# Query products of the next tile one per slot, its scores two slots later and last in their slot

## The edit

The eight query products of the next tile (`QUERY_AT`) stand in slots 4, 5, 5, 6, 6, 7, 7, 8 before, and in slots 4 to 11 after, one in each. The scores (`SCORE_AT`) stand in slots 10, 14 to 38 before, and in 12, 16 to 40 after; in its slot a score now comes behind the piece of `LATE_PE`. The four additions stand last in slots 4, 8, 12 and so on, before and after. The start of the search, its tail, the exponentials and the spreading of indices are defined from `SCORE_AT` and so stand two slots later; ScalarE's two copies of the spread `x` stand one slot later.

```diff
@@ -1200,8 +1200,8 @@
         LAG = 1
         X_AT = 1
         TURN_AT = 3
-        QUERY_AT = [4 + hh - hh // 2 for hh in range(PKH)]
-        SCORE_AT = [10 + 4 * hh for hh in range(PKH)]
+        QUERY_AT = [4 + hh for hh in range(PKH)]
+        SCORE_AT = [12 + 4 * hh for hh in range(PKH)]
         SEARCH_AT = SCORE_AT[0] + 1
         TAIL_AT = SEARCH_AT + 4 * PKH - 1
         EXP_AT = TAIL_AT + 6
@@ -1500,10 +1500,12 @@
                         spread_x(t, 3)
                     for _ in range(SPREAD_AT.count(s)):
                         next(found, None)
-                    for _ in range((s == TURN_AT) + QUERY_AT.count(s) + SCORE_AT.count(s)):
+                    for _ in range((s == TURN_AT) + QUERY_AT.count(s)):
                         next(ahead, None)
                     for _ in range(LATE_PE.count(s)):
                         next(later, None)
+                    for _ in range(SCORE_AT.count(s)):
+                        next(ahead, None)
                     late(t * SLOTS + s - LAG)
                 for _ in ahead:
                     pass
@@ -1600,8 +1602,8 @@
                 spread_x(t, 3)
                 for s in range(SLOTS):
                     diag(t, s)
-                    if t + 1 < TILES and s in (60, 61):
-                        spread_x(t + 1, s - 60)
+                    if t + 1 < TILES and s in (SPREAD_AT[2] + 3, SPREAD_AT[2] + 4):
+                        spread_x(t + 1, s - SPREAD_AT[2] - 3)
                     if t + 1 < TILES:
                         if s == TURN_AT:
                             turned(t + 1)
```

## The program it belongs to

```python
q = (x @ Wq + bq).reshape(-1, N_HEADS, D_KEYS)
q1, q2 = (q[..., :HALF], q[..., HALF:])
s1 = jnp.einsum('bhc,hnc->bhn', q1, keys[:, 0])
s2 = jnp.einsum('bhc,hnc->bhn', q2, keys[:, 1])
s1t, i1 = lax.top_k(s1, TOP_K)
s2t, i2 = lax.top_k(s2, TOP_K)
...
scores, best = lax.top_k(all_scores, TOP_K)
indices = jnp.take_along_axis(all_idx, best, axis=-1)
w_d = w_down[indices]
w_u = w_up[indices]
inner = jnp.einsum('bd,bhkd->bhk', x, w_d)
vals = jax.nn.relu(inner) * jax.nn.softmax(scores, axis=-1)
out = jnp.einsum('bhk,bhkd->bd', vals, w_u)
```

## Baseline

| what | before |
|---|---|
| time, median of 3 | 2705.99 us (2703.05 to 2706.26) |
| profiled execution | 2694.64 us, its span 2692.8 us |
| PE busy | 2282.1 us (85%) |
| PE weight load busy | 1289.8 us (48%) |
| DVE busy | 1455.4 us (54%) |
| ACT busy | 740.0 us (27%) |
| POOL busy | 1034.3 us (38%) |
| granted clock of TensorE, mean | 0.907 |

### Its profile

One profiled execution on the slowest core, in us unless ns is written; L12 is line 12 of the kernel. 1 busy time (PEld: TensorE's weight loads), 2 busy tenths in 40 slices (PEclk: granted clock), 3 DMA queues, 4 the chain that ended last, 5 costly groups with the idle time before them and its releaser, 6 DMA issues.

```text
span 2692.8 us, 29245 instructions
## 1 busy us (share of the span) xinstructions
PE 2282.1 (85%) x10140; PEld 1289.8 (48%) x10140; DVE 1455.4 (54%) x3903; ACT 740.0 (27%) x1837; POOL 1034.3 (38%) x886
## 2 busy tenths in 40 slices
PE   3999989998899999999999778777887778888543
PEld 2666656765444444444665554443444434444200
DVE  3765675545566500001335257676767777767674
ACT  1346231211110001000336223433334333333222
POOL 0056877770111100000000025565655656556675
PEclk9999999999899999999999888888989888888655
DMA  9934145559566530432013328888888888889898
GB/s 302 291 87 130 2 95 111 124 118 227 179 186 188 147 74 0 119 103 76 1 17 87 115 99 299 301 324 297 318 300 311 310 308 313 301 291 327 332 361 327
DMA packets 242913, 531.69 MB, mean 197 GB/s; under 512 B 103774, under 2 KB 105173, under 8 KB 238611
## 3 DMA queue, kind: packets, MB, share of 16 engines
q0 software_dynamic: 170032, 379.99, 43.5%
q1 hardware_dynamic: 64413, 144.24, 17.8%
q10 hardware_dynamic: 8330, 5.71, 0.7%
HBM read 493.10 MB, written 48.92 MB: 201 GB/s over the span
## 4 chain that ended last, share of the span: by engine, by line
PE 68%; DVE 16%; issue 6%; DMA 4%; another core or an unknown queue 2%; ACT 2%; POOL 1%; SPq 0%; POOLq 0%; DVEq 0%; ACTq 0%
PE bank L1107 13%; PE bank L1084 5%; PE bank L1421 5%; PE bank L940 4%; PE bank L951 4%; PE bank L1438 4%; PE bank L1429 4%; PE bank L1313 3%; PE bank L708 3%; PE bank L600 3%; PE bank L614 3%; PE bank L607 3%; PE bank L1094 2%; PE bank L640 2%
## 5 line engine op out<-in xcount | busy, mean ns | idle before, releaser
L1282 POOL DMA_INDIRECT qv<-in_L_ffn_rows,qv x162 | 162.4, 1003 | 817.5 <-DVE qv L1693 680.7
L1576 ACT ACTIVATE stage<-stage,qv 128x32 f32<-128x32 f32 x640 | 203.3, 320 | 481.9 <-issue 185.0
L309 POOL DMA_INDIRECT adj<-e_cnt,e_idx x80 | 166.8, 2085 | 213.7 <-issue 181.4
L1421 PEld LDWEIGHTS bank<-stage,big 128*128 128x128 f32 x1280 | 181.2, 211 | 106.1 <-issue 75.6
L1421 PE MATMUL bank<-stage,big 128*128 128x125 f32 x1280 | 194.0, 300 | 28.0 <-ACT stage L1543 26.3
L1282 POOL DMA_INDIRECT big<-in_L_ffn_rows,qv x160 | 163.4, 1021 | 133.3 <-PE bank L1438 86.8
L1282 POOL DMA_INDIRECT ring_more<-in_L_ffn_rows,qv x159 | 163.2, 1026 | 115.0 <-PE bank L1438 75.5
L309 POOL DMA_INDIRECT adj_b<-e_cnt,e_idx x80 | 164.2, 2052 | 45.1 <-issue 28.4
L1282 POOL DMA_INDIRECT h<-in_L_ffn_rows,qv x159 | 159.1, 1001 | 52.1 <-issue 43.9
L1107 PE MATMUL bank<-big,wreg 125*125 125x512 f32 x400 | 172.0, 592 | 0.0
L1107 PE MATMUL bank<-big,qv 125*125 125x512 f32 x400 | 171.8, 592 | 0.0
(11 more groups left out here) (248 smaller groups left out, 4152.6 us busy)
## 6 DMA issues: line engine op xcount, KB each, us to landing
wreg<-in_L_gnn_basis SPq DMA_DIRECT2D x30, 1024.0 KB
stage<-in_L_gnn_basis POOLq DMA_DIRECT2D x45, 512.0 KB, 4.9
big<-in_L_mix_W SPq DMA_DIRECT2D x4, 4096.0 KB
adj<-adj_b POOLq DMA_DIRECT2D x9, 1328.1 KB, 23.2
adj<-wreg SPq DMA_DIRECT2D x5, 2187.5 KB
adj_b<-wreg SPq DMA_DIRECT2D x5, 2187.5 KB
wreg<-adj SPq DMA_DIRECT2D x10, 1093.8 KB
qv<-adj SPq DMA_DIRECT2D x10, 1093.8 KB
```

The costliest lines, as they stand in the source:

```text
L309: nc.gpsimd.indirect_dma_start(out=(adj, adj_b)[g % 2], out_offset=bass.IndirectOffsetOnAxis(ap=e_idx[:, g:g + 1], axis=0), in_=e_cnt[:, g ...
L1282: nc.gpsimd.indirect_dma_start(out=ring[place(t, s)], out_offset=None, in_=a["L0_ffn_rows"], in_offset=bass.IndirectOffsetOnAxis(ap=slots_ ...
L1421: mm = nc.tensor.matmul(psum[F_BANKS[n % 2]][:, 0:P], w1_sb[:, k, 128 * n:128 * n + 128], y1_t[:, k, :], start=(k == 0), stop=(k == KC - 1))
L1576: nc.scalar.activation(wsel[:, s % DRING, :], mask, ACT.Relu, scale=inner[:, s:s + 1]).then_inc(p_diag, 1)
```

## On the chip

Slower: a run takes 1.1% more time than it did.

The kernel with the change takes 2735.11 us (median of 10 runs, 2720.98 to 2742.11) against 2705.57 us before (10 runs beside it): a ratio of 1.0106, 95% interval 1.0086 to 1.0126. It is slower.

A forecast was written before the change was run, and what follows sets the result against it. Additions in TensorE's program order were taken to hold back GpSimd's gathers. Per tile 2.8 to 1.4 us won minus 0.7 to 1.4 us lost, about 1 us, on nine tiles gave 9 us: 2697 us, range 2676 to 2719.

The forecast's parts named there:

- What bounds the kernel: the additions hold back the gathers.: After the query products begin, GpSimd's gathers wait for TensorE's additions to free buffers: 7.00 us, then 5.76 us.
- Four products, not seven, ahead of slot 8's additions win 2.8 us.: Slot 8: with one query product per slot, four stand ahead of the additions, which come about 2.8 us earlier.
- Slot 12's additions come 1.4 us earlier.: Slots 8 to 12: three products stand there, a 0.70 us score leaves, 1.30 us idle fills; additions about 1.4 us earlier.
- A score directly ahead of an addition costs 0.7 us, once or twice a tile.: Slots 12, 16 to 40: where TensorE waits anyway, a score now delays the addition some 0.7 us, once or twice a tile.
- The tail two slots later moves the index products and the spreads "but not their length".: End of the search: ending two slots later moves index products and spreads without changing their length; no cost given.
- About 1 us a tile won, 2697 us.: Per tile 2.8 to 1.4 us won, 0.7 to 1.4 us lost; about 1 us on nine tiles, 9 us.
- The way to the other side that I gave: Score delays up to slot 40, index products meeting the next tile: 13 us later, 2719 us; chance of slower 0.29.

The follow-up runs named there:

- The split: Changed kernel with the second index product in slot 57, behind slot 56's additions, and VectorE's copy of it four steps later: 2706.89 us, ratio 1.0014.
- Queries alone: Kernel before with only the query products one per slot in slots 4 to 11; scores, search and tail as before: 2712.02 us, ratio 1.0029.

## Review

### Why the prediction was wrong

The main cause of the slowdown is at the end of each tile, not where the queries are. The change defines the search's tail from the scores' slots, so TensorE's two index products (16 small matmul calls each, which bring the row numbers and their weights into the layout that the gathers and products need) moved from slots 52 and 53 to 54 and 55. Additions of gathered rows, which free the ring's buffers, stand last in slots 52 and 56. Before, the products stood on either side of those of slot 52; now both stand between them and those of slot 56. The interval up to slot 56 grew from 9.0 to 12.6 us and GpSimd's wait before the next tile's first gather from 3.2 to 7.2 us; over all the additions from slot 52 to slot 64 it waited 7.5 us a tile instead of 5.0 us. With only the second product moved back behind an addition (to slot 57) and everything else of the change left as it was, the kernel took 2706.89 us, a ratio of 1.0014 (0.9991 to 1.0037), where the change gave 1.0106 (1.0086 to 1.0126). With the change's tail alone in the old kernel the ratio was 1.0101, and with all of the change but its tail 1.0009.

Point by point:

- *What bounds the kernel: the additions hold back the gathers.* Right. In all five kernels with both products between two groups of additions GpSimd waited 6.8 to 7.5 us on average before a tile's first gather, in the other five 2.5 to 3.2 us.
- *Four products, not seven, ahead of slot 8's additions win 2.8 us.* Right: 10.8 us became 8.0 us, and in one tile GpSimd's wait for them went from 5.76 to 2.99 us.
- *Slot 12's additions come 1.4 us earlier.* They come 2.1 us earlier (17.1 us over two intervals became 15.0 us). The sum was wrong in itself: the 2.8 us won, three products (2.84 us) added, a score (0.70 us) and an idle 1.30 us taken away make 2.0 us, and a score still stands ahead of these additions, now in slot 12, which leaves 1.3 us. Where the other 0.8 us come from is not worked out.
- *A score directly ahead of an addition costs 0.7 us, once or twice a tile.* Undersized. The interval up to slot 24's additions grew by 3.4 us (3.5 us became 6.9 us), in this one place. The price of a score was taken as its 0.70 us. In the six tiles VectorE stands 2.7 to 3.7 us in its search, waiting for slot 20's score, which TensorE reaches only behind the 3.70 us output projection. The next score then waits 4.6 to 4.7 us for that search, with the additions behind it. That the order behind the projection is what does it was only argued. The run that put the scores ahead of the other pieces again had a new stall of 3.79 us in front of that projection and does not show it.
- *The tail two slots later moves the index products and the spreads "but not their length".* This is the step that failed. I counted length, and asked only whether more work was added. The tail's new place was put at nothing. The same products took a place where no addition stands between them, and with the rest of the tail this cost 3.3 us a tile from the additions of slot 48 to those of slot 64 (27.3 us became 30.6 us), of which 2.5 us are the same matmuls at a lower granted clock (TensorE busy 24.4 us, before 21.9 us). The interval up to slot 48 took 1.0 us more, and up to slot 44 gains and losses cancel (80.5 and 80.8 us).
- *About 1 us a tile won, 2697 us.* The measured sum is 4.5 us a tile lost by the traces and 29.5 us in all by the medians, which is 3.3 us on each of nine tiles; the traces show more since the profiled execution of the kernel before lies 11 us under its median. The way to the other side that I gave (2719 us) named the scores' delays; it did name that the index products meet the next tile's start, but gave that no price.
- Lateness as such is not the cause. With the old kernel's tail one slot later, which already puts both products between the additions of slots 52 and 56, the ratio was 1.0122, no less than the 1.0101 with two. With VectorE's search steps in their old slots and only the products, the spreads of x and the copies late it was 1.0098.

A gap of 9 us is mostly bridged by the buffers gathered ahead; eight gathers, which GpSimd issues in about 10 us, are what it has left when four buffers wait for their additions. This is how I read why one gap of 13 us costs more than two of 9 us. The waits fit it (7.5 against 5.0 us over slots 52 to 64), and so do the two tiles of the kernel before that have a gap of 12.4 or 13.1 us and are its longest in this stretch, but no run varied the ring's depth.

What stays open: no run moved the two index products without the two spreads of x, which stand together between the additions of slots 56 and 60 in all five kernels that cost about 1%. The split also puts more work between the two products, so it does not tell an addition between them from mere distance. TensorE's idle time in front of the products is no measure of the loss: it was 3.1 us a tile in the changed kernel, 3.5 us before and 1.3 us with them split. Moving only the two spreads of x in the old kernel gave a ratio of 1.0051 (1.0025 to 1.0076) without the long wait of GpSimd, and yet they were free in the kernel with the split products. Queries alone gave 1.0029 (1.0001 to 1.0058), since the three products moved ahead of a wait on ScalarE's exponentials, which grew (2.58 us in a tile where it had been 1.30 us); with the scores later as well that wait was gone, and with the tail put back the kernel was level (1.0009), so no run shows a gain from the queries.

### What to carry to other kernels

When a list of slots is derived from another, a shift of one moves work that the change was not about: follow every piece to the nearest event that frees a buffer and count what stands between two such events, not how long the pieces are. Where a ring's buffers are released in groups, two heavy pieces on either side of a release can be cheaper than both on one side of it; here a shift of the tail by a single slot cost 1.2%. Add to a gap what it does to the granted clock behind it. Price a piece in front of a release by what it waits for, not by its own length.

### What the runs showed of the hardware

- The many small matmuls of an index product (about 0.2 us each) come with idle stretches of mostly 0.4 to 1.2 us that the profile ascribes to nothing ("issue"): 29.1 us of such idle time ahead of these matmuls over the changed kernel, 21.3 us over the one before, 11.7 us with the products split. Why TensorE stands there is open. Of two products with only one feed-forward piece between them the first ran through in 0.45 to 0.63 us in five of six tiles of the changed kernel, and the second took 3.9 to 5.4 us.
- Such stalls move with the order of the stream: with the scores ahead of the pieces one of 3.79 us appeared in front of the output projection, where the changed kernel had waited 1.68 us for ScalarE.
- Behind such a stretch the granted clock can be the lower level, 1.2 GHz, for a while: in the changed kernel it was 0.50 from 2172.48 to 2176.18 us, and the feed-forward pair took 2.07 us, 1.12 us elsewhere. In the tile shown of the split kernel, whose longest stall in the products was 1.19 us, it stayed at 1.00. That is part of why one long gap costs more. From slot 52 to slot 56 the granted clock was 0.64 to 0.86 in the six tiles of the changed kernel and 0.70 to 1.00 in those of before, and TensorE's busy time from the additions of slot 48 to those of slot 64 was 24.4 and 21.9 us a tile for the same matmuls.
